# Order of SP's issues: loads of the turned tile's first half ahead of the stores of its second half

**Trace summary.** The page is one execution under the profiler, slowest core; times in us unless marked ns, Lnnn a source line. Parts: engine busy times, 40 slices in busy tenths (PEclk is TensorE's granted clock), DMA queues, the critical chain, the costliest instruction groups (busy, mean ns, idle before and its releaser), DMA issues.

```text
span 2630.8 us, 37178 instructions
## 1 busy us (share of the span) xinstructions
PE 2305.1 (88%) x10052; PEld 1939.6 (74%) x10052; DVE 2178.9 (83%) x5558; ACT 1813.3 (69%) x1265; POOL 1194.5 (45%) x2952
## 2 busy tenths in 40 slices
PE   6879999999999999999976999989599999999834
PEld 3458887888888888887765878868487788878734
DVE  6498888888988888888715999988899999988983
ACT  3677777777787777777129777768478777877630
POOL 0134444444444444445003565545455555665452
PEclk9989999999999999999988999989799999999977
DMA  4247777777777777876792777757377767776644
GB/s 155 74 125 184 192 186 204 211 187 188 193 205 201 186 193 192 212 206 175 191 293 87 194 201 209 202 143 191 104 197 209 204 177 196 192 194 182 173 107 104
DMA packets 710707, 474.85 MB, mean 180 GB/s; under 512 B 556256, under 2 KB 627488, under 8 KB 693984
## 3 DMA queue, kind: packets, MB, share of 16 engines
q1 hardware_dynamic: 710368, 471.43, 66.8%
HBM read 305.63 MB, written 165.68 MB: 179 GB/s over the span
## 4 chain that ended last, share of the span: by engine, by line
issue 36%; POOLq 17%; DVE 16%; PE 13%; SPq 5%; POOL 5%; DMA 4%; DVEq 4%
POOLq L492 17%; PE psA L661 9%; DMA AT<-t_s 4%; DVEq L834 4%; SPq L374 3%; DVE M L924 3%; DVE cand L931 3%; DVE E L1136 2%; DVE E L1008 2%; POOL thr L526 2%; PE psR L642 2%; DVE M L1125 2%; SPq L385 1%; PE psL L618 1%; PE psL L619 1%
## 5 line engine op out<-in xcount | busy, mean ns | idle before, releaser
L661 PE MATMUL psA<-XA,AT 128*128 128x256 f32 x4096 | 953.4, 393 | 183.0 <-DMA AT<-t_s 183.0
L661 PEld LDWEIGHTS psA<-XA,AT 128*128 128x128 f32 x4096 | 827.5, 203 | 294.6 <-DMA AT<-t_s 199.9
L642 PE MATMUL psR<-XB,adj 128*128 128x257 f32 (+1 forms) x4096 | 912.4, 380 | 0.0
L642 PEld LDWEIGHTS psR<-XB,adj 128*128 128x128 f32 x4096 | 778.2, 190 | 116.0 <-DMA adj<-adj_dram 0.3
L761 ACT ACTIVATE sink<-E,thr 128x4096 uint8<-128x4096 f32 x192 | 712.2, 3709 | 215.8 <-DVE thr L909 109.7
L768 ACT ACTIVATE sink<-E,thr 128x4096 uint8<-128x4096 f32 x192 | 712.3, 3710 | 15.0 <-issue 0.4
L1136 DVE TENSOR_SCALAR_CACHE_REDUCE E<-psL 128x1024 f32<-128x1024 f32 x256 | 309.1, 1220 | 115.4 <-PE psL L619 104.5
L931 DVE MAX8 cand<-M 128x8 f32<-128x256 f32 x1040 | 352.2, 411 | 4.9 <-issue 0.2
L806 ACT ACTIVATE E<-E,negmax 128x4096 f32<-128x4096 f32 x64 | 237.0, 3704 | 159.6 <-DVE negmax L1189 159.6
L924 DVE SCALAR_TENSOR_TENSOR M<-E,thr 128x2048 f32<-128x2048 f32 x130 | 305.5, 2351 | 28.4 <-POOL thr L530 23.1
L618 PE MATMUL psL<-K,qt 128*128 128x512 f32 x512 | 229.8, 449 | 91.1 <-DVE E L1136 69.9
(11 more groups left out here) (175 smaller groups left out, 1977.5 us busy)
## 6 DMA issues: line engine op xcount, KB each, us to landing
adj<-adj_dram SPq DMA_DIRECT2D x512, 256.0 KB, 8.6
t_s<-M SPq DMA_DIRECT2D x512, 256.0 KB, 4.1
AT<-t_s SPq DMA_DIRECT2D x512, 256.0 KB, 6.2
qt<-q_s SPq DMA_DIRECT2D x64, 128.0 KB, 9.5
XB<-x_dram SPq DMA_DIRECT2D x4, 1024.0 KB, 9.8
zf<-x_s SPq DMA_DIRECT2D x32, 128.0 KB, 9.6
y_s<-y_t SPq DMA_DIRECT2D x32, 128.0 KB, 9.6
z_s<-z_t SPq DMA_DIRECT2D x32, 128.0 KB, 1.9
```

What stands on the lines that cost most here:

```text
L642: last = nc.tensor.matmul(psR[:, 0:w], adj[:, j % RING, k * P:(k + 1) * P], XB[:, jt, 0:w], start=False, stop=(jt == NT - 1))
L661: last = nc.tensor.matmul(psA[:, 0:D], lhs[:, h, j // 2, j % 2], XA[:, jt, 0:D], start=(jt == 0), stop=(jt == NT - 1))
```

**Timings so far.**

| what | before |
|---|---|
| device time, median of 3 | 2645.26 us |
| profiled execution, its own time | 2632.61 us |
| its span | 2630.8 us |
| mean granted clock of TensorE | 0.949 |
| PE busy | 2305.1 us (88%) |
| DVE busy | 2178.9 us (83%) |
| ACT busy | 1813.3 us (69%) |
| POOL busy | 1194.5 us (45%) |
| stores t_s<-M | x512, 256 KB each, 4.1 us from issue to landing (median) |
| loads AT<-t_s | x512, 256 KB each, 6.2 us from issue to landing (median) |

**Computes.**

```python
def _ref(X, S, W1, W2, W3, U1, U2, g, b):     # X 4096x256, S 4096x4096
    R = S + eye; R = R / R.sum(-1)
    Z = 0; Xf = X; Xa = X
    for n in range(2):
        q = Xa @ W1.T @ W2.T; k = Xa @ W3.T
        A = top_p(softmax(q @ k.T), 0.9)      # keep the largest until their sum is 0.9, then rescale rows
        Xf = R @ Xf
        Xa = A @ Xa
        Z = Z + Xf @ U1[n].T + Xa @ U2[n].T
    return layernorm(X + Z) * g + b
h = relu(layernorm(x))
out = x + _ref(h, adj, ...)
```

**Modification.** In the body of SP, the call that loads the first half of the turned tile moves ahead of the call that stores its second half. Nothing else is changed.

```diff
                 if tile(b - 1):
                     store_turned(G - 1, 0)
                     pieces(first_piece[n, b] + RING - places(n, b - 1)[3])
+                    load_turned(G - 1, 0)
                     store_turned(G - 1, 1)
-                    load_turned(G - 1, 0)
                     pieces(first_piece[n, b] + RING)
                     load_turned(G - 1, 1)
```

**After the run.** Slower: a run takes 4.6% more time than it did.

| what | before | after |
|---|---|---|
| device time, median (4 runs each, one more of before than ahead) | 2644.00 us | 2766.48 us (2758.15 to 2769.11) |
| profiled execution, its own time | 2632.61 us | 2769.11 us |
| its span | 2630.8 us | 2767.3 us |
| ratio of after to before | | 1.0465, 95% interval 1.0428 to 1.0503 |

The change made the kernel 122.5 us slower.

The account below looks back on a forecast made before the run. PE (88% busy) and DVE (83%) were taken to share the bound. Step 0's 31 x (2.8 - 1.7) = 34 us plus step 1's 31 x 3.4 = 105 us, less some 35 us, gave about +104 us: 2749 us, range 2675 to 2800.

Parts of the forecast that it names:

- The forecast of slower: Whole kernel: slower by over 0.2%, about +104 us to 2749 us, range 2675 to 2800 us, chance 0.88.
- DVE's stall in each body: DVE's second listing into M waits for the second half's stores, about 2.8 us per body in step 0, 3.4 in step 1.
- The delay of the stores: SP's queue: second half's stores start about 3.9 us later, behind a wait of about 1.2 us and 2.8 us of loads' issue.
- The margin: Before the change, second stores land ahead of DVE's second listing by 1.1 us in step 0 and 0.5 us in step 1.
- The discount of 35 us: Taken off the summed stalls, some 35 us, for bodies where DVE has slack or the listing comes late.
- PE's gain: Step 0: AT lands about 3 us earlier, removing about 1.7 us per body of PE's wait and of DVE's for logits.
- In step 1 PE's gain only gives it more slack: Step 1: DVE's own chain sets a body of about 35 us, so PE's earlier AT saves no time.
- The other side: Second stores land 3 us sooner than taken, DVE's stall vanishes, PE's gain remains: near 2600 us; faster by over 0.2%, 0.07.

**Why the prediction was right in sign and size, and where its terms missed.**

**Main cause.** With the loads of the first half in front, the stores of the second half land too late for DVE, which waits for them before it lists values into that half of M: 231.7 us in all instead of 4.7 us. With DVE's second listing put into the other half of M, so that it has nothing to wait for, and SP's new order kept, the kernel took 2592.8 us, 0.985 of its kernel before (2632.7 us); with the change alone it took 2766.5 us, 1.047 of its own (2644.0 us). This is shown. What the change was worth on the good side is shown too: against the same moved listing in the old order (2644.9 us), the earlier loads gain 52 us.

**The forecast of slower, 2749 us in a range of 2675 to 2800 us**, held: 2766.5 us. DVE's stall in each body was forecast as the mechanism, and it was the mechanism. That the sum came so near is in part luck, since its terms were off in both directions.

**The delay of the stores was too small.** The forecast let the second half's stores start 3.9 us later and kept their issue time. Measured in step 0 (medians), they start 2.9 us later, since the four loads issue in 1.7 us rather than the 2.8 us assumed, but their own issue then takes 6.2 us instead of 4.3 us. It ends, and the last store lands, 5.0 us later. With half of the loads ahead the issue took 4.9 us, and with a pause of SP but no loads ahead 3.7 us, so it is the loads in front that lengthen it. The Trainium skill, Perfetto Trace Analysis, section DMA Instruction — HWDGE, says that the profiled time of such an instruction covers a wait for the descriptor generator, its use and the pushing of a semaphore, and leaves out the movement of data. The trace agrees with the last part: a store whose issue took 0.56 us landed 5.9 us after that issue began. Which of the three parts grew behind the loads no run here shows.

**The margin was too small as well.** The forecast took it that the stores landed 1.1 us ahead of the second listing in step 0 and 0.5 us in step 1, by adding the median time to landing near the end of the issue in one body of each step. In those two bodies the trace has the last store landing at 623.15 and 1814.84 us, 2.1 and 1.3 us ahead. Over the 31 bodies of each step the mean margin was 3.1 and 1.5 us, as the listing often came later than in the bodies read. The discount of 35 us for late listings and slack was meant for this, but it was not read from rows.

**PE's gain could not be subtracted from the stall.** The forecast took 1.7 us of stall back in each body of step 0, because PE and with it DVE would wait less. But the stall lies behind DVE's wait for logits and ends with a landing that is counted from the first turn. DVE did wait less for logits in step 0, 5.8 us instead of 67.1 us (2.0 us a body), and stalled longer for it. About half of that relief came from the stall itself, which gives PE time: the stretch from the first turn to the first listing fell by 2.06 us with the stall and by 0.98 us with the listing moved. What lengthens a body of step 0 is the landing's 4.85 us of delay less the margin of 3.1 us, 1.75 us, where 2.8 - 1.7 = 1.1 us was forecast: +54 us in step 0 instead of +34 us.

**The size of PE's gain was about half of the forecast in step 0.** It was forecast that most of PE's wait for AT would go, 1.7 us a body. With the stall in place it rose, from 45.4 to 60.7 us between 300 and 1300 us. With the listing moved it was 46.0 us in the old order and 25.5 us in the new, and DVE's wait for logits was 49.7 and 27.4 us. A body of step 0 became 0.93 us shorter by it, 29 us in all.

**"In step 1 PE's gain only gives it more slack" was wrong.** DVE also waited there for the attention product, 16.2 us in ten of the bodies, and after the change no such wait is left there. With the moved listing, step 1 was 14 us shorter in the new order than in the old (1136.8 against 1150.8 us over 31 bodies). Under the change the second listing of step 1 came 2.97 us later and the stretch behind it was 0.35 us shorter, so step 1 came to +81 us, against +105 us before the discount.

**The other side**, that the second stores would land sooner without other stores beside them, did not happen. Its price was nearly right: had the stall vanished, it gave about 2600 us, 45 us under before, and the kernel without the stall came out 40 us under its kernel before, 52 us with the moved listing in both. It put all of that into step 0, where the traces show 29 us, with 14 us in step 1.

**What stays open.** How much of the stores' longer issue comes from a full queue and how much from the memory traffic of the loads was not separated. Loads issued from another engine's queue were not tried. The granted clock of TensorE was 0.938 with the change and 0.959 with the stall taken away. What of the 174 us between these two went by the clock was not separated either; PE holds nothing of the chain that ended last with the change.

**What to carry to other kernels.**

When transfers are reordered on one queue, price both ends: who gets data earlier, and who waits for the source buffer of the transfer that was put back. A store has a consumer too, the next writer of its buffer. Compare its landing with that writer's start, over many bodies and not in one. Here that margin was 3.1 us in the mean in step 0 and 1.5 us in step 1. Delays inside it were nearly free (half of the loads ahead cost 18 us, not half of 122), and delays beyond it entered every body. A gain that lies ahead of such a stall, on the same engine, must not be subtracted from it. Where the next writer can use space that is already free, the same reorder turns from a loss of 122 us into a kernel 40 us faster than the one before.

**What the runs showed of the hardware.**

The issue time of a DMA was not a property of the transfer alone. In one body after the change, one of the four stores behind the loads took 4.46 us to issue and the shortest 0.56 us, as this view of them says:

```profile
L374 SPq DMA_DIRECT2D t_s<-M x4: 555/766/4459, 635.0 to 640.9; - x4
...
DMA to landing us min/median/max: 3.7/6.5/7.2
```

In every variant it was the third of the four that varied: its median issue was 2.1 us in the kernel before, 2.6 us with two loads ahead, 3.9 us with four, and 0.95 us where SP only paused. The other three had medians of 0.6 to 1.1 us throughout.

The loads became faster in turn, 4.9 us from issue to landing instead of 6.2 us (medians of the page), and the adjacency pieces 5.8 us instead of 8.6 us, without the kernel with the change gaining by it. The mean granted clock of TensorE was 0.938 after, 0.949 before and 0.959 with the stall taken away; PE's busy time grew by 49 us from before to after for the same instructions.
